# A table decoder built as a tree of blends and predicated copies, spread over other stages, and cross attention operands filled to 128 rows and 32 columns

## The chip, the cores and the metric

The kernel runs on one NeuronCore of a Trainium2 chip. The metric is the device time of one execution in microseconds (us); lower is better. All times below are in us unless another unit stands beside them. TensorE is called PE, VectorE DVE, ScalarE ACT, GpSimd POOL, and SP is the engine that issues the DMAs.

## The reference

A decoder layer on x of shape (2, 512, 1024), float32. Three blocks follow one another: self attention with 4-bit weights, a second block ("rat") with its own read, attention, write, read, gated product and write, and a feed forward product whose weights are looked up in a 16-entry table. Cut to what matters here:

```python
x = x + attn(layernorm(x))                  # 32 query heads, 8 key heads, head size 128
x = x + layer_forward(layernorm(x))
x = x + ffn(layernorm(x))

def layer_forward(hs):                      # hs: (2, 512, 256*4)
    o = attention(rat_read(hs, 3 outputs))  # 16 heads of size 16, causal, softmax
    hs = rat_write(hs, o)
    g, u = rat_read(hs, 2 outputs)
    return rat_write(hs, silu(g @ ctx[0].T) * (u @ ctx[1].T))

def dequant_kbit(qweight, lut, bit):        # bit = 4: qweight[p] holds bit p of each code
    for p in range(bit):
        idx |= ((qweight[p][:, :, None] >> shifts) & 1).reshape(O, I) << p
    return take_along_axis(lut, idx, axis=1)  # (1024, 1024), a table of 16 values per row
y = einsum('bsi,oi->bso', x, dequant_kbit(qweight, lut4, 4)) + bias
```

The reference takes an 8-bit version for rows of x whose norm is above 64; the normalised rows have a norm near 32, so both kernels compute the 4-bit one alone.

## The kernel before

There are 1024 tokens, cut into NT = 8 tiles of 128 rows; features are cut into KT = 8 tiles of 128. The program is a series of blocks, each with its own instruction list per engine, hand-written semaphores, and a meeting of all engines between two blocks. In order of time, with where each begins in the profiled execution:

- self attention (0 to 1209), then `make_constants` (1209.8), which loads small arrays through SP one after another and waits for them, `rope_angles` (1217.6) and `residual_norm` (1224.9). None of the first is touched.
- `rat_read` "r1" (1265): per tile PE transposes h (L909), multiplies it by a block-diagonal weight (L917), DVE takes statistics (L966, L969), runs a chain of six small operations for the inverse root (`rsqrt_newton`, L793 to L798) and scales (L959), PE transposes back (L933), ACT scales into `inT` (L993). DVE's list for tile i is: statistics of tile i, `finish` of tile i-1, then decoder work.
- `cross_attention` (1395.7): 8 groups of 4 heads. q and k of a group lie in `x_ring` as 64 rows (head size 16, four parts of high and low halves) plus 8 rows for the maxima, so 72 of 128 rows are used. PE multiplies k and q twice, once for the row maxima (`maxima`, L1239) and once for the exponentials (`scores`, L1264), each with a 128x128 mask product added, then by v (`weigh`, L1278) with 17 weight columns a head: 16 of v and one of ones for the sum. Groups are overlapped by a table of steps; ACT copies the maxima of a group into its q rows once (L1414).
- `rat_write` "w1" (1590): PE products with `odT`, ACT evacuates, then ACT forms a softplus over all tiles (abs, exp, log; the log is L1569), DVE waits for it (semaphore `l1`), and DVE, ACT and POOL update h tile by tile (L1595 to L1643).
- `rat_read` "r2" (1764), `mlp` (1894: 16 steps of two 128x512 products, SiLU on ACT, a product on DVE L1700), `rat_write` "w2" (2012), `final_norm` (2146), `feed_forward` (2187.6: 16 units of 8 products, L1910, an add on DVE L1923, output DMAs).

The table decoder (`Dequantiser`) makes the feed forward weights, one row tile o of 128x1024 at a time, o = 0 to 7, while other stages run. For each o DVE first builds the 4-bit codes (`codes`, L1822 to L1836), then for every table value v = 0 to 15 writes `(code == v) * lut[v]` (`pick`, L1848, 128x1024) into one of two buffers, and POOL adds each of v = 1 to 15 onto the sum (`add`, L1857). Pick v waits for add v-2, as there are two buffers. PE transposes the finished tile in two groups of four (`turn`, L1868) with a copy into `fT` behind each. Row tiles 0 and 1 are made in r1 (four picks per token tile), 2 and 3 in w1 ahead of DVE's wait for `l1`, 4 and 5 in r2, 6 and 7 in mlp (two picks per step). Turns stand in w1 (0, 1), at the head of r2 (2, 3), and in mlp (4, 5 at its head, 6 inside, 7 at its end).

Of the kernel before, what the change touches and what calls it, by code (L numbers as in the profile page):

```python
# [10 lines left out]
I32 = mybir.dt.int32  # L11
ALU = mybir.AluOpType
# [3 lines left out]
P = 128  # L16
# [841 lines left out]
def rat_read(nc, name, h, rw, gam, bet, n_out, ident, eps, half_mask, inT, deq, turn_o, make_o, fT=None, spill=()):  # L858
# [3 lines left out]
    with ExitStack() as ctx:  # L862
# [19 lines left out]
        def _(pool):  # L882
# [5 lines left out]
            for o in make_o:  # L888
                deq.add(pool, o)

        @block.sync
        def _(sp):
            deq.load(sp, make_o[0])
            for dst, src in spill:
                sp.dma_start(dst, src).then_inc(moved, 16)
            deq.load(sp, make_o[1])
            if spill:
                sp.wait_ge(moved, 16 * len(spill))

        @block.tensor  # L900
        def _(pe):
# [20 lines left out]
            def turn_y(i):  # L922
                pe.wait_ge(yn_done, n_out * (i + 1))
                if i == 0 and turn_o:
                    pe.wait_ge(deq.copied, 2 * (turn_o[-1] + 1))
# [11 lines left out]
            for o in turn_o:  # L937
                deq.turn(pe, o, p_t[0])
# [11 lines left out]
        def _(dve):  # L950
# [12 lines left out]
            for i in range(NT):  # L963
# [9 lines left out]
                for n in range(4 * i, 4 * i + 4):  # L973
                    deq.pick(dve, make_o[n // 16], n % 16)
# [3 lines left out]
        def _(act):  # L978
# [17 lines left out]
            for o in turn_o:  # L996
                deq.copy(act, o, p_t[0], fT)
# [85 lines left out]
def cross_attention(nc, inT, qkvT, swapT, cos_r, sin_r, mask, ident, ident_r, ident_bf, ring, o_all, kept):  # L1083
# [5 lines left out]
    with ExitStack() as ctx:  # L1089
# [8 lines left out]
        v_aug = sb("x_v", [P, NT, XNH, XHD + 1])  # L1098
# [65 lines left out]
        def _(pool):  # L1164
# [14 lines left out]
            pool.memset(v_aug[:, :, :, XHD:XHD + 1], 1.0).then_inc(ones, 1)  # L1179
            add(0)  # L1180
# [14 lines left out]
        def _(pe):  # L1195
# [72 lines left out]
            def weigh(g, stage):  # L1268
# [6 lines left out]
                for kt in PV_TILES[stage]:  # L1275
                    for j in range(GH):
                        u, c = [(u, c) for u, parts in enumerate(S_UNITS) for jj, k, c in parts if (jj, k) == (j, kt)][0]
                        ins = pe.matmul(p_w[32 * j:32 * j + XHD + 1, kt * P:S], v_aug[:, b * QT + kt, hg * GH + j, :],  # L1278
# [34 lines left out]
        def _(dve):  # L1313
# [51 lines left out]
            r8 = slice(ROWS, ROWS + 2 * GH)  # L1365
            dve.tensor_tensor(sel[r8], ident[r8, ROWS:ROWS + GH], ident[r8, ROWS + GH:ROWS + 2 * GH],
# [21 lines left out]
        def _(act):  # L1388
            def rows(g):
                act.activation(k_rows(g)[ROWS:], sel[ROWS:ROWS + 2 * GH].unsqueeze(2).to_broadcast([2 * GH, GH, S]),  # L1390
# [20 lines left out]
            def copy_max(g):  # L1411
                act.wait_ge(max_turned, g + 1)
                act.wait_ge(s_done, (g + 1) * STEP)
                act.activation(q_rows(g)[ROWS:], p_t[ROWS:ROWS + 2 * GH, :].unsqueeze(1).to_broadcast([2 * GH, GH, S]),  # L1414
# [16 lines left out]
            act.wait_ge(sel_made, 1)  # L1431
# [5 lines left out]
            act.wait_ge(ones, 1)  # L1437
# [15 lines left out]
def rat_write(nc, name, h, srcT, n_k, odT, bias_row, duT, du_b, ones, ident, src=None, fetch=(), prefetch=(), deq=None, turn_o=(), make_o=(), fT=None, ha=None):  # L1453


    with ExitStack() as ctx:
# [9 lines left out]
        bb = [sb(f"{name}bb{i}", [P, XH, 3]) for i in range(2)]  # L1466
# [6 lines left out]
        p_w = psum(name + "pw", [P, 512])  # L1473
# [4 lines left out]
        fetched = sem(name + "fetched")  # L1478
        block = ctx.enter_context(nc.Block())

        @block.sync
        def _(sp):
            for o in make_o[:1]:
                deq.load(sp, o)
            for dst, from_dram in prefetch:
                sp.dma_start(dst, from_dram).then_inc(fetched, 16)
            for o in make_o[1:]:
                deq.load(sp, o)
# [8 lines left out]
        def _(pe):  # L1497
# [32 lines left out]
            for i in range(NT + 2):  # L1530
# [4 lines left out]
                for o in turn_o[i:i + 1]:  # L1535
                    deq.turn(pe, o, p_w)
# [6 lines left out]
        def _(act):  # L1543
            for i in range(NT + 3):
# [30 lines left out]
        def _(dve):  # L1575
            link = Chain(dve, chain)
            for o in turn_o:
                deq.copy_by_vector(dve, o, p_w, fT)
            for o in make_o:
                for v in range(16):  # L1580
                    deq.pick(dve, o, v)
# [18 lines left out]
            def update(i):  # L1600
# [5 lines left out]
                dve.scalar_tensor_tensor(out=bb[j][:].rearrange("p (s r) c -> p s (r c)", r=RH),  # L1606
# [4 lines left out]
                link(dve.tensor_tensor(bb[j][:], bb[j][:], out.unsqueeze(2).to_broadcast([P, XH, 3]), ALU.mult))  # L1611
# [495 lines left out]
```

## Time and profile before

| | us |
|---|---|
| median of 3 runs | 2295.88 |
| lowest and highest | 2289.52, 2305.74 |
| the profiled execution, its own time | 2305.74 |
| its span in the trace | 2303.8 |

| engine | busy | share of the span | instructions |
|---|---|---|---|
| PE | 1675.4 | 73% | 6912 |
| DVE | 1445.7 | 63% | 2104 |
| POOL | 1041.9 | 45% | 657 |
| ACT | 785.2 | 34% | 1513 |

The profile's page gives the whole span; since every block has another limit, the views used below are cut to stretches. A windows row gives a stretch, its length, busy time with the number of instructions for PE, PE's weight loads, DVE, ACT and POOL, then TensorE's granted clock as a share of 2.4 GHz (1.00 is 2.4 GHz, 0.50 is 1.2 GHz), the DMA share and GB/s. A timeline row gives start, duration, engine, line, operation, output<-inputs, form and count, and in brackets the idle time before it and what ended it; a row of several instructions (x4) is merged.

### The profile page before, as it was taken

The numbers are of one execution on the slowest core, as the hardware profiler recorded it, in microseconds if no ns is written. First come the engines' busy times: TensorE is split into PE (matmuls) and PEld (weight loads), VectorE is DVE, ScalarE is ACT, GpSimd is POOL, SyncE is SP. The second block draws the span as 40 slices with busy tenths as digits, with TensorE's granted clock in tenths as the row PEclk, the third lists the DMA queues.
The fourth block names the chain that finished last, engine by engine and source line by source line (L and its number), as shares of the span: only waits on it lengthen the run. The fifth ranks groups of instructions, "written<-read, shape, count | busy, mean of one in ns | idle before, by whom it ended". The sixth has DMA issues, their size and how long they took to land. (4 is left out here: it accounts for less than half of the span.)

```text
span 2303.8 us, 23774 instructions
## 1 busy us (share of the span) xinstructions
PE 1675.4 (73%) x6912; PEld 1098.0 (48%) x6912; DVE 1445.7 (63%) x2104; ACT 785.2 (34%) x1513; POOL 1041.9 (45%) x657
## 2 busy tenths in 40 slices
PE   3599999999989999999972437998202428490299
PEld 3366666666656666666642434564102323150244
DVE  6488787877767777787756674443367654307800
ACT  2255455445445454455420222344201211013200
POOL 1255454444445444454430563100896767706530
PEclk9899999999999999999995657668655559695599
DMA  3010111111110110111002104332000000002001
GB/s 133 28 37 28 46 46 38 37 47 33 32 48 28 47 37 29 46 37 29 18 19 98 64 2 92 73 55 73 1 0 2 2 1 2 0 0 82 0 28 46
DMA packets 28039, 84.40 MB, mean 37 GB/s; under 512 B 5876, under 2 KB 7176, under 8 KB 27400
## 3 DMA queue, kind: packets, MB, share of 16 engines
q1 hardware_dynamic: 27912, 82.87, 12.0%
q8 instruction: 60, 0.98, 0.2%
q14 instruction: 67, 0.55, 0.1%
HBM read 70.27 MB, written 12.58 MB: 36 GB/s over the span
## 5 line engine op out<-in xcount | busy, mean ns | idle before, releaser
L602 POOL TENSOR_TENSOR prob<-prob,inv_total 128x512 f32<-128x512 f32 (+3 forms) x256 | 189.7, 745 | 400.9 <-DVE inv_total L537 400.9
L492 DVE SCALAR_TENSOR_TENSOR acc<-pj,sc_o,acc 128x1024 f32<-128x1024 f32 x232 | 293.7, 1278 | 99.3 <-PE pj L623 92.5
L492 DVE SCALAR_TENSOR_TENSOR q_acc<-pj,sc_q,q_acc 128x1024 f32<-128x1024 f32 x224 | 286.5, 1279 | 40.1 <-PE pj L623 32.0
L623 PE MATMUL pj<-ctx_hi,w_o 128*128 128x512 f32 x528 | 238.2, 451 | 28.5 <-DVE kv_acc L492 13.5
L623 PE MATMUL pj<-zT_hi,w_q 128*128 128x512 f32 x512 | 225.5, 440 | 2.5 <-DVE q_acc L492 2.0
L623 PE MATMUL pj<-ctx_lo,w_o 128*128 128x512 f32 x528 | 207.9, 394 | 0.0
L676 PE MATMUL ps<-kT,qT 128*128 128x512 f32 (+3 forms) x512 | 187.5, 449 | 26.3 <-issue 13.8
L623 PE MATMUL pj<-zT_lo,w_q 128*128 128x512 f32 x512 | 203.5, 397 | 0.0
L1857 POOL TENSOR_TENSOR d_w<-d_w,dm_pick 128x1024 f32<-128x1024 f32 x60 | 164.2, 2736 | 77.7 <-DVE dm_pick L1848 70.5
L435 ACT ACTIVATE prob<-ps,low_max 128x512 f32<-128x512 f32 (+3 forms) x256 | 134.3, 527 | 163.3 <-DVE low_max L530 149.2
L700 PE MATMUL pv<-probT,v 128*128 128x512 f32 (+3 forms) x512 | 169.6, 433 | 0.0
L623 PEld LDWEIGHTS pj<-ctx_hi,w_o 128*128 128x128 f32 x528 | 99.0, 188 | 116.6 <-DVE acc L492 47.2
L623 PE MATMUL pj<-zT_hi,w_kv 128*128 128x512 f32 x256 | 129.8, 507 | 22.0 <-ACT w_kv L371 12.8
L530 DVE TENSOR_REDUCE low_max<-ps 128x1 f32<-128x512 f32 (+3 forms) x256 | 122.1, 481 | 35.5 <-PE ps L679 35.5
L576 POOL TENSOR_TENSOR swapped<-swapped,sin_t 128x1024 f32<-128x1024 f32 x40 | 95.6, 2391 | 106.6 <-ACT swapped L383 106.6
L592 POOL TENSOR_TENSOR acc<-acc,spare 128x1024 f32<-128x1024 f32 x32 | 76.6, 2394 | 143.8 <-ACT spare L375 143.8
L425 ACT ACTIVATE probT<-pt 128x512 f32<-128x512 f32 (+3 forms) x256 | 111.3, 435 | 67.4 <-PE pt L690 65.7
L690 PE MATMUL pt<-ident,prob 128*128 128x128 f32 x640 | 116.6, 280 | 22.4 <-POOL prob L602 13.6
L676 PEld LDWEIGHTS ps<-kT,qT 128*128 128x128 f32 x512 | 94.1, 191 | 63.0 <-ACT prob L435 29.4
L1857 POOL TENSOR_TENSOR d_w<-d_w,acc 128x1024 f32<-128x1024 f32 x30 | 86.9, 2897 | 71.3 <-DVE acc L1848 67.3
L623 PEld LDWEIGHTS pj<-zT_hi,w_q 128*128 128x128 f32 x512 | 97.8, 191 | 41.7 <-issue 12.6
L690 PEld LDWEIGHTS pt<-ident,prob 128*128 128x128 f32 x640 | 73.1, 141 | 85.7 <-issue 45.2
(312 smaller groups left out, 3569.9 us busy)
## 6 DMA issues: line engine op xcount, KB each, us to landing
raw_o<-in_w_o SPq DMA_DIRECT2D x33, 512.0 KB, 3.6
raw_q<-in_w_q SPq DMA_DIRECT2D x32, 512.0 KB, 3.5
x_ring<-qk_kept SPq DMA_DIRECT2D x64, 128.0 KB, 4.7
ln_x<-in_x SPq DMA_DIRECT2D x8, 512.0 KB, 6.5
raw_kv<-in_w_k SPq DMA_DIRECT2D x8, 512.0 KB, 3.6
raw_kv<-in_w_v SPq DMA_DIRECT2D x8, 512.0 KB, 4.0
x<-in_x SPq DMA_DIRECT2D x8, 512.0 KB, 6.4
x_kept<-x SPq DMA_DIRECT2D x1, 4096.0 KB, 11.2
```

The lines of the kernel that those rows point to most:

```text
L425: act.activation(probT[:, b, 0:qt + 1, qt * P:(qt + 1) * P], pt[:, 0:(qt + 1) * P].rearrange("p (k c) -> p k c", c=P), ACT.Copy).then_inc( ...
L435: act.activation(prob[:, k % PROBS, 0:w], ps[n % 2][:, 0:w], ACT.Exp, bias=low_max[:, n:n + 1], scale=-1.0, accum_out=total[:, n:n + 1]).t ...
L492: dve.scalar_tensor_tensor(out=dst, in0=pj[slot][:], scalar=scale, in1=dst, op0=ALU.mult, op1=ALU.add).then_inc(evac_v, 1)
L530: dve.tensor_reduce(low_max[:, n:n + 1], ps[n % 2][:, 0:(qt + 1) * P], AX.X, ALU.min).then_inc(max_done, 1)
L576: pool.tensor_tensor(t2, t2, tab[:].unsqueeze(1).to_broadcast([P, B, S]), ALU.mult).then_inc(mul, 1)
L592: pool.tensor_tensor(acc[:, n, :], acc[:, n, :], spare[:], ALU.add).then_inc(spare_added, 1)
L602: pool.tensor_tensor(prob[:, k % PROBS, 0:w], prob[:, k % PROBS, 0:w], inv_total[:, n:n + 1].to_broadcast([P, w]), ALU.mult).then_inc(norm ...
L623: ins = pe.matmul(pj[slot][:, b * S:(b + 1) * S], lhs, part[:, b * S:(b + 1) * S], start=n == 0, stop=n == 1)
L676: pe.matmul(ps[n % 2][:, 0:w], qT[:, b * S + qt * P:b * S + (qt + 1) * P], kT[:, par, b * S:b * S + w], start=True, stop=False)
L690: ins = pe.transpose(pt[:, c * P:(c + 1) * P], prob[:, k % PROBS, c * P:(c + 1) * P], ident[:])
L700: ins = pe.matmul(pv[:, c * P:S], v[:, par, b * S + c * P:b * S + (c + 1) * P], probT[:, b, c, c * P:S], start=c == 0, stop=c == QT - 1)
L1857: pool.tensor_tensor(w, w, self.picks[v % 2], ALU.add).then_inc(self.summed, 1)
```

## The change

Two parts. The first is a new decoder. All code planes and table rows are loaded once, in `make_constants`. Codes are no longer built. A row tile is made in halves of 128x512 (h = 0 to 15), a half in four quarters. Bit 0 of the code becomes a number 0 or 1 (`low_bit`, two DVE operations), bits 1 to 3 become masks (`high_bits`, three). For each of the 8 pairs of table values ACT computes `low * (lut[2k+1] - lut[2k]) + lut[2k]` (`blend`); DVE then selects with seven predicated copies, a tree (`merge`). POOL has no part in it. r1 and r2 have no decoder work now; w1 has 8 quarters (o = 0), mlp 24 (o = 1 to 3), w2 8 (o = 4) and feed_forward 24 (o = 5 to 7). Turns 0 to 3 stand in mlp, 4 to 7 in feed_forward, whose units now run over the first 512 output columns for all tiles and then over the second, with 16 stores of half the size. The second part fills cross attention: q and k are used with all 128 rows (the rest zero) and v with 32 columns a head (15 zero).

```diff
-def rat_read(..., inT, deq, turn_o, make_o, fT=None, spill=()):
+def rat_read(..., inT, spill=()):
-            for o in make_o:
-                deq.add(pool, o)
-                for n in range(4 * i, 4 * i + 4):
-                    deq.pick(dve, make_o[n // 16], n % 16)
 def cross_attention
-        v_aug = sb("x_v", [P, NT, XNH, XHD + 1])
+        v_aug = sb("x_v", [P, NT, XNH, 2 * XHD])
-            return hq[g % RING][0:ROWS + 2 * GH]
+            return hq[g % RING][:]
-            return hk[g % RING][0:ROWS + 2 * GH]
+            return hk[g % RING][:]
+            pool.memset(v_aug[:, :, :, XHD + 1:], 0.0).then_inc(ones, 1)
-                        ins = pe.matmul(p_w[32 * j:32 * j + XHD + 1, kt * P:S], ...
+                        ins = pe.matmul(p_w[32 * j:32 * (j + 1), kt * P:S], ...
 def rat_write (ACT, inside the loop over tiles; DVE, ahead of the wait for l1)
+                for q in quarters[i:i + 1]:
+                    deq.blend(act, q)
-            for o in make_o:
-                for v in range(16):
-                    deq.pick(dve, o, v)
+            for q in quarters:
+                deq.merge(dve, q)
+            dve.wait_ge(deq.merged, 7 * (quarters[-1] // QUARTERS + 1))
 def mlp
+        turn_at = {1: 0, 9: 1, 14: 2}
                 act.activation(sg[n % 2][:], p_g[n % 3][:], ACT.Silu).then_inc(silu, 1)
+                for q in range(mlp_quarter(n), mlp_quarter(n + 1)):
+                    deq.blend(act, q)
                 dve.tensor_tensor(yT[:, m, b * S:(b + 1) * S], p_u[n % 3][:], ...
-                for v in (2 * (n % 8), 2 * (n % 8) + 1):
-                    deq.pick(dve, KT - 2 + n // 8, v)
+                for q in range(mlp_quarter(n), mlp_quarter(n + 1)):
+                    deq.merge(dve, q)
 class Dequantiser
+    def low_bit(self, dve, h):
+        t = self.low[h % 2]
+        if h >= 2:
+            dve.wait_ge(self.blended, 8 * (h - 1))
+        dve.tensor_tensor(t.rearrange("p (w b) -> p w b", b=32), self.words(h, 0), shift, ALU.logical_shift_right)
+        dve.tensor_scalar(t, t, 1, None, ALU.bitwise_and).then_inc(self.low_done, 1)
+    def high_bits(self, dve, h):
+        for n in range(3):
+            dve.tensor_tensor(self.mask[n].rearrange(...), self.words(h, n + 1), bit, ALU.bitwise_and)
+    def blend(self, act, q):
+        ...
+            if t == 1 and pair >= 2:
+                act.wait_ge(self.merged, 7 * h + pair - 1)
+            dst = self.pair[pair % 2] if t else (self.part[pair - 1] if pair else self.sum_of(h))
+            act.activation(dst, self.low[h % 2], ACT.Identity, bias=self.lut[:, o, 2 * k:2 * k + 1],
+                           scale=self.step[:, o, k:k + 1]).then_inc(self.blended, 1)
+    def merge(self, dve, q):
+        if pair == 0:
+            if q in STAGES:
+                self.low_bit(dve, h)
+            self.high_bits(dve, h)
+        dve.wait_ge(self.blended, 8 * h + 2 * pair + 2)
+        self.keep(dve, part[pair - 1] if pair else total, self.mask[0], self.pair[pair % 2])
+        if pair == 1:
+            self.keep(dve, total, self.mask[1], part[0])
+        if pair == 2 and QUARTERS * (h + 1) not in STAGES:
+            self.low_bit(dve, h + 1)
+        if pair == 3:
+            self.keep(dve, part[1], self.mask[1], part[2])
+            self.keep(dve, total, self.mask[2], part[1])
 def feed_forward
+        turn_at = {1: 4, 4: 5, 7: 6, NT: 7}
+            for u in range(UNITS):
+                g, i = u // NT, u % NT
+                if u in turn_at:
+                    deq.turn(pe, turn_at[u], p_w)
+                if u == NT:
+                    pe.wait_ge(deq.copied, 2 * KT)
+                if u >= 4:
+                    pe.wait_ge(added, u - 3)
 make_constants, loads
+   (pos[:], a["pos"]), (inv[:], a["inv"])] + deq.loads()      # 8 planes, 8 table rows
+            dve.wait_ge(loaded, 16 * len(loads))
+            deq.make_steps(dve)
```

What the lists of the engines show at the places that the prediction speaks of. In these rows `r1st` and `r1yn` are the statistics and the scaled output of the first read, `d_pick` a pick. DVE's list in r1, before, for one token tile:

```order
L966 BN_STATS r1st<-r1py 128x6 x3
L969 BN_AGGR r1mv<-r1st 128x2 x3
L793 RECIPROCAL r1r<-r1sd 128x3
L794 TENSOR_SCALAR r1t<-r1mv 128x3
L795 TENSOR_TENSOR r1t<-r1t,r1r 128x3
L796 TENSOR_TENSOR r1t<-r1t,r1r 128x3
L797 TENSOR_SCALAR r1t<-r1t 128x3
L798 TENSOR_TENSOR r1t<-r1t,r1r 128x3
L959 TENSOR_SCALAR r1yn<-r1py,r1mv,r1t 128x256 x3
L1848 TENSOR_SCALAR d_pick<-d_code,d_lut 128x1024 x4
```

Of the change the same list is these rows without the last one (with lines 958, 961 and 951 in the place of 966, 969 and 959), and then the next tile's statistics.

DVE's list at the first steps of mlp; `m_u` and `m_sg` are the two factors of a step's product, `dm_t` the decoder's working tiles, `d_w` the row tile that is made. Before:

```order
L1700 TENSOR_TENSOR acc<-m_u,m_sg 128x512
L1822 TENSOR_TENSOR d_x<-d_planes,d_shr 128x512
L1826 TENSOR_SCALAR d_x<-d_x 128x128 x4
L1828 TENSOR_TENSOR d_x<-d_x 128x128
L1829 TENSOR_TENSOR d_x<-d_x 128x128
L1830 TENSOR_TENSOR d_nib<-d_x 128x128
L1832 TENSOR_TENSOR dm_code<-d_nib,d_shj 128x1024
L1836 TENSOR_SCALAR dm_code<-dm_code 128x1024
L1848 TENSOR_SCALAR d_w<-dm_code,d_lut 128x1024
L1848 TENSOR_SCALAR dm_pick<-dm_code,d_lut 128x1024
L1700 TENSOR_TENSOR acc<-m_u,m_sg 128x512
```

and now:

```order
L1675 TENSOR_TENSOR acc<-m_u,m_sg 128x512
L1821 TENSOR_TENSOR dm_t<-d_planes,d_shift 128x512
L1825 TENSOR_SCALAR dm_t<-dm_t 128x512
L1832 TENSOR_TENSOR dm_t<-d_planes,d_bit 128x512 x3
L1859 COPY_PREDICATED d_w<-dm_t 128x512
L1675 TENSOR_TENSOR acc<-m_u,m_sg 128x512
L1859 COPY_PREDICATED dm_t<-dm_t 128x512
L1859 COPY_PREDICATED d_w<-dm_t 128x512
L1859 COPY_PREDICATED dm_t<-dm_t 128x512
L1821 TENSOR_TENSOR dm_t<-d_planes,d_shift 128x512
L1825 TENSOR_SCALAR dm_t<-dm_t 128x512
L1675 TENSOR_TENSOR acc<-m_u,m_sg 128x512
```

One or two quarters stand between two products, where two picks stood.

PE's list in feed_forward now, the whole of it; `o_p` are the output products, `o_pw` the transposes of a decoded row tile. Before, it was one row of 128 products, `o_p<-fT,zT`:

```order
L1936 MATMUL o_p<-fT,zT 128x512 x8
L1891 MATMUL o_pw<-ident,d_w 128x128 x8
L1936 MATMUL o_p<-fT,zT 128x512 x24
L1891 MATMUL o_pw<-ident,d_w 128x128 x8
L1936 MATMUL o_p<-fT,zT 128x512 x24
L1891 MATMUL o_pw<-ident,d_w 128x128 x8
L1936 MATMUL o_p<-fT,zT 128x512 x8
L1891 MATMUL o_pw<-ident,d_w 128x128 x8
L1936 MATMUL o_p<-fT,zT 128x512 x64
```

Four turns now stand among the products, the last of them ahead of the second half.

## Rows read from the trace of the kernel before

**Rows 1.** Windows: length; busy (count) PE, PEld, DVE, ACT, POOL; clock, DMA, GB/s.
```profile
1280.00:1395.00 115.00, 38.56 (x184) 36.33 (x184) 78.25 (x157) 24.84 (x65) 80.79 (x30) 0.58 0.00 1
...
1630.00:1701.00 71.00, 0.00 (x0) 0.00 (x0) 23.88 (x34) 8.58 (x5) 62.47 (x23) 0.50 0.00 1
...
1772.00:1893.00 121.00, 48.78 (x220) 44.61 (x218) 79.91 (x148) 24.63 (x56) 80.86 (x30) 0.51 0.00 1
1893.00:2006.00 113.00, 68.69 (x152) 29.87 (x152) 48.01 (x68) 14.86 (x25) 81.04 (x30) 0.82 0.01 2
...
2014.00:2079.00 65.00, 63.43 (x182) 33.99 (x180) 0.00 (x0) 9.23 (x25) 0.00 (x0) 0.89 0.08 31
```

**Rows 2.** Timeline, first read, one tile: start, us, engine, line, output<-inputs [idle before].
```profile
1274.03 1.09 DVE L966 BATCH_NORM_STATS2 r1st<-r1py 128x6 f32<-128x256 f32 x3 [9.27 <-PE r1py L917]
...
1313.07 1.08 DVE L966 BATCH_NORM_STATS2 r1st<-r1py 128x6 f32<-128x256 f32 x3
...
1315.61 2.24 DVE L796 TENSOR_TENSOR r1t<-r1t,r1r 128x3 f32<-128x3 f32 x1
...
1318.29 1.45 DVE L959 TENSOR_SCALAR r1yn<-r1py,r1mv,r1t 128x256 f32<-128x256 f32 x3
...
1320.91 3.53 PEld L917 LDWEIGHTS r1py<-r1wbd,r1hT 128*128 128x128 f32 x16
...
1326.97 1.09 DVE L966 BATCH_NORM_STATS2 r1st<-r1py 128x6 f32<-128x256 f32 x3
```

**Rows 3.** Timeline, residual norm: the same small chain with POOL idle.
```profile
1238.33 0.11 DVE L793 RECIPROCAL r_r<-r_sd 128x1 f32<-128x1 f32 x1
...
1239.43 0.81 DVE L842 TENSOR_SCALAR h<-x,r_mv,r_t 128x1024 f32<-128x1024 f32 x1
```

**Rows 4.** Windows in cross attention, 10 us each, columns as in rows 1.
```profile
1500.00:1510.00 10.00, 10.00 (x48) 6.60 (x47) 3.70 (x8) 2.39 (x4) 0.00 (x0) 0.50 0.00 0
...
1550.00:1560.00 10.00, 10.00 (x81) 6.66 (x80) 6.39 (x13) 5.60 (x11) 0.00 (x0) 1.00 0.59 82
```

**Rows 5.** Timeline, ScalarE, cross attention: the once-per-group copy of the maxima.
```profile
1439.37 1.87 ACT L1414 ACTIVATE x_ring<-x_pt 8x2048 fp32r<-8x2048 f32 x1 [15.80 <-PE x_pt L1252]
...
1532.88 1.87 ACT L1414 ACTIVATE x_ring<-x_pt 8x2048 fp32r<-8x2048 f32 x1 [1.46 <-PE x_pt L1252]
...
1547.18 1.87 ACT L1414 ACTIVATE x_ring<-x_pt 8x2048 fp32r<-8x2048 f32 x1 [0.57 <-PE x_pt L1252]
...
1559.82 1.87 ACT L1414 ACTIVATE x_ring<-x_pt 8x2048 fp32r<-8x2048 f32 x1 [0.58 <-PE x_pt L1252]
```

**Rows 6.** Timeline of the two writes around their last logarithm: first w1, then w2.
```profile
1635.12 2.23 ACT L1569 ACTIVATE w1e<-w1e 128x2432 f32<-128x2432 f32 x1
...
1763.06 0.96 DVE L1613 TENSOR_TENSOR h<-acc,w1bb 128x768 f32<-128x768 f32 x1 [1.68 <-POOL acc L1643]
...
2087.23 2.69 DVE L1583 SCALAR_TENSOR_TENSOR w2sp<-w2od,w2e 128x2432 f32<-128x2432 f32 x1 [83.65 <-ACT w2e L1569]
...
2145.01 0.96 DVE L1613 TENSOR_TENSOR h<-w2ha,w2bb 128x768 f32<-128x768 f32 x1 [1.68 <-POOL w2ha L1643]
```

**Rows 7.** Timeline, mlp: one pick waiting for POOL; the last transposes of the stage.
```profile
1990.89 0.75 DVE L1848 TENSOR_SCALAR dm_pick<-dm_code,d_lut 128x1024 f32<-128x1024 int32 x1 [2.23 <-POOL d_w L1857]
...
2010.11 1.12 PE L1868 MATMUL m_pw<-ident,d_w 128*128 128x128 f32 x4 [0.69 <-ACT fT L1880]
```

**Rows 8.** The chain that ended last: its long piece.
```profile
2187.59 112.36 PE o_p L1910 x256
```

**Rows 9.** Timeline, single operations that bound the new ones.
```profile
1213.50 0.43 SPq L1946 DMA_DIRECT2D inv<-in_inv  x1
...
1906.50 0.60 ACT L1693 ACTIVATE m_sg<-m_g 128x512 f32<-128x512 f32 x1 [4.01 <-PE m_u L1678]
...
1907.74 0.68 DVE L1822 TENSOR_TENSOR d_x<-d_planes,d_shr 128x512 int32<-128x512 int32 x1
...
2090.35 2.55 DVE L1588 RECIPROCAL w2rb<-w2nb 128x384 f32<-128x384 f32 x1
```

More of the change, by code:

```diff
@@ L1790, in __init__ @@
-        self.link = None
+        self.planes = sb("d_planes", [P, KT, 4, 32], I32)
+        self.lut, self.step = sb("d_lut", [P, KT, 16]), sb("d_step", [P, KT, 8])
+        self.shift, self.one, self.bit = (sb(f"d_{n}", [P, 32], I32) for n in ("shift", "one", "bit"))
+        self.w = [sb(f"d_w{i}", [P, D])[:] for i in range(2)]
+        self.low = self.mask = self.part = self.pair = None
+        self.made, self.bits, self.low_done, self.mask_done, self.blended, self.merged, self.turned, self.copied = (
+            sem(f"d_{n}") for n in ("made", "bits", "low", "mask", "blended", "merged", "turned", "copied"))
@@ L1792, in use, with borrow @@
+    def borrow(self, tiles):
+        self.low = [t.bitcast(I32) for t in tiles[0:2]]
+        self.mask = [t.bitcast(I32) for t in tiles[2:5]]
+        self.part, self.pair = tiles[5:8], tiles[8:10]
     def use(self, name, ctx, nc):
         sb, _, _ = scope(nc, ctx)
-        self.code = sb(name + "code", [P, D], I32)[:]
-        self.picks = [sb(f"{name}pick{i}", [P, D])[:] for i in range(2)]
-    def borrow(self, tiles):
-        self.code, self.picks = tiles[0].bitcast(I32), tiles[1:3]
+        self.borrow([sb(f"{name}t{i}", [P, HALF])[:] for i in range(10)])
@@ L1851, in add @@
-    def add(self, pool, o):
-        w = self.w[o % 2]
-        for v in range(1, 16):
-            pool.wait_ge(self.picked, 16 * o + v + 1)
-            if v > 1:
-                pool.wait_ge(self.summed, 15 * o + v - 1)
-            pool.tensor_tensor(w, w, self.picks[v % 2], ALU.add).then_inc(self.summed, 1)
+        pool.iota(self.shift[:], pattern=[[1, 32]], base=0, channel_multiplier=0).then_inc(self.made, 1)
+        pool.iota(self.one[:], pattern=[[0, 32]], base=1, channel_multiplier=0).then_inc(self.made, 1)
@@ L1926, in _ @@
+        @block.scalar
+        def _(act):
+            for u in range(NT + 1):
+                if u in turn_at:
+                    deq.copy(act, turn_at[u], p_w, fT)
+                if u < FFN_STEPS:
+                    for q in range(ffn_quarter(u), ffn_quarter(u + 1)):
+                        deq.blend(act, q)
         @block.sync
         def _(sp):
-            for i in range(NT):
-                sp.wait_ge(added, 2 * i + 2)
-                sp.dma_start(out_t[i], res[i % 2][:]).then_inc(stored[i % 2], 16)
@@ L1931, in _ @@
-            for i in range(2):
-                sp.wait_ge(stored[i], 16 * (NT // 2))
+            for u in range(UNITS):
+                g, i = u // NT, u % NT
+                sp.wait_ge(added, u + 1)
+                sp.dma_start(out_t[i][:, g * 512:(g + 1) * 512], res[u % 4][:]).then_inc(stored[u % 4], 16)
+            for i in range(4):
+                sp.wait_ge(stored[i], 16 * (UNITS // 4))
 def make_constants(nc, ident, ident_r, eps, mask, half_mask, ones, deq, loads):
```

240 lines of the change are left out of this document (106 added, 134 removed).

## The prediction

> **What bounds the kernel now.** I read the windows by stage first, and in each stage looked for the engine that is never free. Self attention (the first 1209 us) is not touched. In the first read [rows 1] PE has 38.6 us of work in 115, DVE 78.3 and POOL 80.8: nobody is full, so something goes back and forth. The timeline of one tile shows it [rows 2]: from the statistics of one tile to those of the next it is 13.9 us (1313.07 to 1326.97), and a step of the six small operations takes 2.24 us although it holds three numbers a row; POOL's additions run beside it. The second read has the same picture, and in w1 from 1630 to 1701 PE does nothing at all and POOL 62.5 us of additions [rows 1]. In mlp a pick waits 2.23 us for POOL [rows 7], and POOL is busy 81 of 113 us, PE 68.7. In four stages the decoder's pick and add loop is the bound. Feed forward is another thing: one chain of PE for 112.36 us [rows 8]. In cross attention PE is busy all the time, 10.00 of 10 us, in both stretches of rows 4, but with 48 products at a granted clock of 0.50 (1.2 GHz) in one and 81 at 1.00 (2.4 GHz) in the other. The maxima are copied once per group: 107.8 us from the first to the sixth copy (1439.37 to 1547.18, five intervals; the second to fourth copies are not shown) and 12.64 us for one interval at the full clock (1547.18 to 1559.82) [rows 5].
>
> **What a half tile costs now.** DVE: `low_bit` and the three masks are five 128x512 integer operations, the nearest row 0.68 [rows 9], so 3.4. Seven predicated copies of 128x512 are not in the trace. From below: a two-input operation of that size, 0.68; not under half of it, as none of the rows has two 32-bit inputs faster. From above, were it two passes, 1.3; the far bound is the slowest row of DVE, the reciprocal, 2.55 for 384 elements, 3.4 for 512 [rows 9]. I take 0.66, the mask and the source being two inputs like those of the 0.68 row: 4.6, so 8.0 a half, 2.0 a quarter. ACT: eight blends at the 0.60 of a 128x512 activation [rows 9], 4.8, beside DVE: it can run one quarter ahead (`pair` has two buffers), so DVE sets the pace.
>
> **Stage by stage, against the profiled execution (2305.74; span 2303.8 and 1.9 around it).**
>
> *Constants, +6.* 16 more DMAs on SP, 0.43 each and a little between them [rows 9], 7.4; the last, small one lands sooner than `qkvT` did, and DVE adds two small operations.
>
> *First read, -58.* Without picks and POOL a tile's chain is: statistics 1.1, aggregates some 0.3, small chain 1.1 (1238.33 to 1239.43 with POOL idle [rows 3]), scaling 1.45 [rows 2]: 4.1 in all. Then six transposes, 1.12 for four [rows 7], so 1.5, then the next products, 3.53 [rows 2]. That is 9.1 at 1.2 GHz; with PE's part halved 6.7. The stage has been at 0.58 [rows 1]; no row tells how often the denser one will be at 1.00, so I take 8.3, between the two. First statistics at 1274.0 as before [rows 2], the second 3.6 later (no transposes back yet), six tiles at 8.3 give 1327, and 10 for the last two `finish` and their evacuation 1337, against 1395.
>
> *Cross attention, -30.* Two of the five intervals hold two late projections each, 16 records of 0.44 (112.36 / 256 [rows 8]), 7.0. At the full clock the five are 5 x 12.64 + 2 x 7.0 = 77.2 against 107.8 [rows 5], -30.6. Does filling rows raise the clock? PE-bound work with all 128 rows is at 0.89 in w2 [rows 1]; the 72-row work of rows 4 sits at 0.50 with no idle time, and later the same work sits at 1.00. Filled, it is like w2's. I take it with 2 in 3. The fill's own cost is small: one more memset on POOL of 1920 elements while it would wait for ACT and DVE, and 32 weight columns instead of 17 under running products.
>
> By the Trainium skill, TensorE: Matmul & The Clock Gate, section "HAM oscillation — how this bites in real kernels", it is idle gaps between bursts that lower the clock, and keeping PE fed keeps it up. By that rule the fill changes nothing, which is the first rival below; the 0.50 beside 10.00 busy us [rows 4] speaks against the rule here.
>
> *w1, -70.* The 8 quarters take 16 of DVE and 10 of ACT inside the 45 us in which PE makes the products, so the wait for `l1` becomes the late one: the logarithm ends at 1637.35 [rows 6]. The two turns at its head go (-4), the blends may hold up evacuations (+2). From there w2, which has no decoder, shows the rest: 2087.23 to 2145.97, 58.7 [rows 6]. So 1694 against 1764.0. The cover is those 45 us; at 3.4 a copy two halves cost 54 and 9 come out.
>
> *Second read, -65.* Two outputs: chain 3.2, four transposes 1.12, products 3.5: 7.8, or 5.5 at full clock; I take 7.1. The two turns at its head go (-4). First statistics 1773, the second at 1776.5, six tiles 1819, tail 8: 1827 against 1893.
>
> *mlp, -43.* Per step PE 8 records of 0.44, 3.5; DVE the product 0.69 and 1.5 quarters, 3.7. 16 steps 59, start 6 (PE at half clock), the three inner turns 5 (PE waits for an ACT copy queued behind blends), the last turn 4: 74, from 1893 to 1968, against 2011. Behind DVE's merges waits the next product, behind that PE (three buffers).
>
> *w2, 0.* 16 us of DVE and 10 of ACT where DVE has 0.00 and ACT 9.2 in 65, PE 63.4 [rows 1].
>
> *Feed forward, +12.* Four turns of about 2 each in PE's chain, 8; and the decoder has 6 halves, 48, and seven adds, 5, with POOL's bias additions slowing DVE at first (+7): 60, where PE reaches the seventh unit after 57. ACT's copy of turn 6 stands behind its last blends, so PE waits 3 or 4.
>
> Sum: 6 - 58 - 30 - 70 - 65 - 43 + 0 + 12 = -248, that is 2058. The profiled execution is the highest of three, 10 over the median. I do not take 10 off: if the spread comes from how long cross attention sits at half clock, the fill removes it with the rest.
>
> **The rivals.**
>
> *The fill does not move the clock* (zero rows may not count as work, or idle time is what matters): cross attention stays as it was, 2058 + 30 = 2088. For it: within one stage the clock changed with no change of operands [rows 4]. Against it: only the 72-row stage sits low while full.
>
> *A predicated copy costs two passes*, 1.2: a half costs 3.8 more. w1 and w2 hide it; mlp and feed forward have 6 halves each and show it, +23 each: 2104. For it: the output must keep what was there. Against: writing under a mask needs no read of it.
>
> *Slower than before:* the copies run at the reciprocal's rate, 3.4. A half is 27.2, 19.2 more; 12 halves in mlp and feed forward +230, w1 +9: 2297, the median of before. It is slower from about 3.5 a copy on. Only one kind of operation on DVE goes so slowly, and that divides; I give it 2 in 100.
>
> **How the numbers follow.** The forecast (copy near 0.66, clock up) has 0.55, from 2032 (both reads at full clock, -20; cross attention free of its slow start too, -6) to 2078 (reads at half clock +11, longer hand-offs between ACT and DVE +9). No clock gain 0.27, about 2075 to 2104. Two passes 0.13, with 2104 in the middle. Slower or no change 0.02, and 0.03 for something else. The range 2032 to 2104 takes in nearly all of the first two and half of the third, 8 in 10. About 1% (23 us) is what a measurement of this kernel can tell from no change; only the slow copy gets there: faster 0.97, same 0.01, slower 0.02.
>
> **What would show each step.** In the changed profile: statistics of consecutive tiles 6.7 to 9.1 apart in the reads; w1 from its logarithm to its last write of h 58.7; COPY_PREDICATED of 128x512 at 0.66; the clock of cross attention above 0.9, its maxima copies 12.6 apart; mlp about 74 long with no engine waiting for POOL; feed forward 124 with PE's longest wait at the third turn. The forecast is wrong if DVE is over 90% busy in mlp and PE waits for it, if cross attention shows 0.5 again, or if blends wait for merges so that ACT and DVE alternate: then a quarter costs 3.2 (both added) in place of 2.0, and 48 of them 58 us more.

## The result, and the profile after

| | before | after |
|---|---|---|
| median | 2334.48 (12 runs) | 2087.77 (12 runs) |
| lowest and highest | 2289.52, 2336.85 | 2078.48, 2101.33 |
| the profiled execution, its own time | 2305.74 | 2086.63 |
| its span | 2303.8 | 2084.7 |

The ratio is 0.909, 95% interval 0.906 to 0.913: faster by 9%. The kernel before has two times, 2280 to 2306 in a few runs and 2331 to 2338 in most (one lay between, at 2314); the ratios in this document compare with the shorter ones (the last one counts the 2314 among them), and the profiled execution is one of those too. Between the two medians of the table lie 247.

The page after, busy time of each engine over the span:

```profile
span 2084.7 us, 23697 instructions
...
PE 1640.7 (79%) x6912; PEld 1079.7 (52%) x6912; DVE 1394.4 (67%) x2087; ACT 876.2 (42%) x1645; POOL 713.9 (34%) x538
```

POOL fell from 1041.9 to 713.9, DVE only from 1445.7 to 1394.4, and ACT took up 91 more. By stage (from its first work to that of the next):

| stage | before | after | difference | forecast |
|---|---|---|---|---|
| constants | 7.8 | 13.7 | +5.9 | +6 |
| first read | 130.6 | 75.4 | -55.2 | -58 |
| cross attention | 194.7 | 172.4 | -22.3 | -30 |
| w1 | 174.0 | 99.5 | -74.5 | -70 |
| second read | 129.5 | 69.2 | -60.3 | -65 |
| mlp | 118.3 | 85.7 | -32.6 | -43 |
| w2, final norm | 175.4 | 175.5 | 0 | 0 |
| feed forward | 116.2 | 136.0 | +19.8 | +12 |
| sum | | | -219 | -248 |

The windows by stage, columns as in [rows 1]: first read, second read, mlp, cross attention after its projections, feed forward.

```profile
1280.00:1346.00 66.00, 40.95 (x216) 38.26 (x214) 29.86 (x120) 27.20 (x70) 0.00 (x0) 0.71 0.02 8
...
1620.00:1687.00 67.00, 50.01 (x224) 45.84 (x224) 23.00 (x96) 24.37 (x57) 0.29 (x2) 0.50 0.00 0
1688.00:1773.00 85.00, 67.49 (x160) 30.49 (x158) 56.78 (x88) 48.67 (x73) 0.00 (x0) 0.88 0.00 0
...
1949.00:2085.00 136.00, 118.97 (x288) 53.43 (x287) 71.71 (x88) 39.58 (x56) 20.55 (x8) 0.95 0.08 31
1440.00:1500.00 60.00, 59.51 (x490) 38.79 (x489) 36.60 (x71) 38.16 (x57) 5.40 (x3) 1.00 0.48 67
```

POOL's 80 us in each read and in mlp are gone. Cross attention runs at 1.00 with 490 products in 60 us, where [rows 4] had 48 in 10 at 0.50 and 81 in 10 at 1.00. The second read is at 0.50 throughout.

One tile of the first read, the timeline (it answers to [rows 2]):

```profile
1292.93 1.09 DVE L958 BATCH_NORM_STATS2 r1st<-r1py 128x6 f32<-128x256 f32 x3 [4.99 <-PE r1py L913]
...
1294.87 0.16 DVE L796 TENSOR_TENSOR r1t<-r1t,r1r 128x3 f32<-128x3 f32 x1
...
1295.47 1.45 DVE L951 TENSOR_SCALAR r1yn<-r1py,r1mv,r1t 128x256 f32<-128x256 f32 x3
...
1297.58 3.39 PEld L913 LDWEIGHTS r1py<-r1wbd,r1hT 128*128 128x128 f32 x16
...
1301.24 1.09 DVE L958 BATCH_NORM_STATS2 r1st<-r1py 128x6 f32<-128x256 f32 x3 [4.33 <-PE r1py L913]
```

The small operation takes 0.16 in place of 2.24, and the next tile's statistics come 8.31 later in place of 13.9. The rest of the old 13.9 shows in the timeline before, behind the scaling that [rows 2] has at 1318.29:

```profile
1319.65 1.41 DVE L1848 TENSOR_SCALAR d_pick<-d_code,d_lut 128x1024 f32<-128x1024 int32 x2
...
1321.12 3.56 PE L917 MATMUL r1py<-r1wbd,r1hT 128*128 128x96 f32 x16
...
1323.30 0.75 DVE L1848 TENSOR_SCALAR d_pick<-d_code,d_lut 128x1024 f32<-128x1024 int32 x1 [2.25 <-POOL d_w L1857]
...
1326.30 0.75 DVE L1848 TENSOR_SCALAR d_pick<-d_code,d_lut 128x1024 f32<-128x1024 int32 x1 [2.25 <-POOL d_w L1857]
```

PE has the next tile's products ready at 1324.68, but the statistics of that tile start at 1326.97, with no idle time, behind the fourth pick, and two picks have waited 2.25 each for POOL. Now DVE has nothing to do there and waits for PE, 4.33 to 5.00 a tile.

ACT's copies of the maxima, once per group (it answers to [rows 5]):

```profile
1388.62 1.87 ACT L1405 ACTIVATE x_ring<-x_pt 8x2048 fp32r<-8x2048 f32 x1 [11.96 <-PE x_pt L1241]
...
1412.06 1.87 ACT L1405 ACTIVATE x_ring<-x_pt 8x2048 fp32r<-8x2048 f32 x1 [4.01 <-PE x_pt L1241]
...
1436.42 1.87 ACT L1405 ACTIVATE x_ring<-x_pt 8x2048 fp32r<-8x2048 f32 x1 [1.46 <-PE x_pt L1241]
...
1449.66 1.87 ACT L1405 ACTIVATE x_ring<-x_pt 8x2048 fp32r<-8x2048 f32 x1 [0.56 <-PE x_pt L1241]
...
1475.22 1.87 ACT L1405 ACTIVATE x_ring<-x_pt 8x2048 fp32r<-8x2048 f32 x1 [0.56 <-PE x_pt L1241]
```

Five intervals take 86.6, against 107.8. From the third copy on they are 12.8 to 13.2 apart (12.6 was forecast), but the first two intervals, 23.4 and 24.4, are not the 19.6 of the sum. PE's timeline there:

```profile
1432.49 0.79 PE L1228 MATMUL x_ps<-x_ring 128*128 128x512 f32 x1 [5.31 <-DMA x_ring<-qk_kept]
1433.08 0.33 PE L1229 MATMUL x_ps<-ident_bf,mask 128*128 128x128 bf16 x1
```

PE stands 5.31 waiting for a transfer into `x_ring`, and its mask products then take 0.33 in place of 0.23 until 1437.7: half clock again. In the profile before, PE had no wait for these transfers.

The second step of mlp, the timeline:

```profile
1696.68 0.81 ACT L1854 ACTIVATE d_w<-dm_t,d_lut,d_step 128x512 f32<-128x512 int32 x1 [1.82 <-DVE dm_t L1825]
...
1698.11 0.57 ACT L1897 ACTIVATE fT<-m_pw 128x512 f32<-128x512 f32 x1
...
1698.74 1.12 PE L1891 MATMUL m_pw<-ident,d_w 128*128 128x128 f32 x4 [4.07 <-ACT fT L1897]
```

And the head of feed forward:

```profile
1948.65 20.90 POOL L1921 TENSOR_TENSOR acc<-acc,bias 128x1024 f32<-128x1024 f32 x8 [22.41 <-POOLq L1682]
...
1951.03 2.81 DVE L1821 TENSOR_TENSOR do_t<-d_planes,d_shift 128x512 int32<-128x512 int32 x1 [5.32 <-POOL acc L1921]
...
1956.25 8.34 DVE L1832 TENSOR_TENSOR do_t<-d_planes,d_bit 128x512 int32<-128x512 int32 x3
...
1964.62 2.75 DVE L1859 COPY_PREDICATED d_w<-do_t 128x512 f32<-128x512 int32 x1
...
1967.41 0.81 ACT L1854 ACTIVATE do_t<-do_t,d_lut,d_step 128x512 f32<-128x512 int32 x1 [7.41 <-DVE d_w L1859]
1968.13 0.58 ACT L1897 ACTIVATE fT<-o_pw 128x512 f32<-128x512 f32 x1
...
1968.76 1.12 PE L1891 MATMUL o_pw<-ident,d_w 128*128 128x128 f32 x4 [10.35 <-ACT fT L1897]
```

In mlp PE's second four transposes wait 4.07 for ACT's copy of the first four, which stands in ACT's list behind a SiLU and blends, and these behind DVE's `low_bit`. In feed forward the same wait is 10.35, and behind it stands something else: DVE's shift takes 2.81 where it takes 0.68 elsewhere, three masks 8.34 in place of 1.9, a predicated copy 2.75 in place of 0.74, as long as POOL adds the bias (1948.65 to 1969.6).

### The profile page after: what moved, and what is told of

The parts are those of the page before. It is cut to its first block and busy times, and to the rows that moved or that the text cites. A ratio compares the mean times of both kernels' runs of the same rounds, so it can differ in the third digit from the quotient of the medians.

```text
span 2084.7 us, 23697 instructions
## 1 busy us (share of the span) xinstructions
PE 1640.7 (79%) x6912; PEld 1079.7 (52%) x6912; DVE 1394.4 (67%) x2087; ACT 876.2 (42%) x1645; POOL 713.9 (34%) x538
## 5 line engine op out<-in xcount | busy, mean ns | idle before, releaser
L676 PE MATMUL ps<-kT,qT 128*128 128x512 f32 (+3 forms) x512 | 187.6, 449 | 26.1 <-issue 13.7
L623 PEld LDWEIGHTS pj<-zT_hi,w_q 128*128 128x128 f32 x512 | 97.8, 191 | 41.7 <-issue 12.8
L1936 PE MATMUL o_p<-fT,zT 128*128 128x512 f32 x256 | 115.0, 610 | 1.6 <-PEq L1682 0.9
L623 PEld LDWEIGHTS pj<-ctx_lo,w_o 128*128 128x128 f32 x528 | 99.7, 189 | 16.4
```

Source lines behind the costliest of these rows:

```text
L623: ins = pe.matmul(pj[slot][:, b * S:(b + 1) * S], lhs, part[:, b * S:(b + 1) * S], start=n == 0, stop=n == 1)
L676: pe.matmul(ps[n % 2][:, 0:w], qT[:, b * S + qt * P:b * S + (qt + 1) * P], kT[:, par, b * S:b * S + w], start=True, stop=False)
L1936: ins = pe.matmul(po[u % 4][:], zT[:, k, i * P:(i + 1) * P], fT[:, k, g * 512:(g + 1) * 512], start=k == 0, stop=k == KT - 1)
```

## The experiments

Each kernel is the changed one with one edit, unless said otherwise; times are medians, and the changed kernel's twelve lie between 2078.48 and 2101.33.

### The fill: taken out, alone, by halves

The edit of the first is the change's own cross attention diff turned round; the second is the kernel before with that diff alone. The third keeps of it only

```diff
-            return hq[g % RING][0:ROWS + 2 * GH]
+            return hq[g % RING][:]
-            return hk[g % RING][0:ROWS + 2 * GH]
+            return hk[g % RING][:]
```

with the zero rows of `sel`, the fourth only the 32 columns of v. (The expectation of the third speaks of 72 rows of q and k; its edit gives them 128.)

> The changed kernel with cross attention as it was before (72 rows of operands, 17 columns of v); the decoder is the new one. Theory A (the fill lifts the clock inside cross attention): the stage, 172.4 us long in the changed kernel's profile, goes back to about 195 with stretches of full PE work at a granted clock of 0.50, and the kernel from 2087.8 to about 2110, or more if the stage stays at half clock longer. Theory B (the clock there follows from what ran before, the first read now being denser, or from idle gaps): the stage stays within 5 us of 172 and the kernel within 5 us of 2088.

> The kernel before with the fill alone; its old decoder stays. Theory A: cross attention falls from 194.7 to about 172 with no full stretch at 0.50 after the projections, the kernel by 22 us or more (if cross attention at half clock is what makes 2334 out of 2296 in other runs of the kernel before, by up to 60, and the times scatter less). Theory B: within 5 us of the kernel before.

> The changed kernel with the operands of the scores filled to 128 rows, but v back to 17 columns. The scores' products have q and k as operands with 72 rows; the products with v have 128 rows but use 17 of 32 columns per head. If rows alone decide the clock: within 4 us of 2087.8. If both are needed: between this and the kernel of e1, some 2095 to 2110.

> The changed kernel with v filled to 32 columns, the score operands back at 72 rows. If rows decide: the same as e1 (about 2110). If columns decide: within 4 us of 2087.8.

| kernel | median | lowest, highest | ratio to before | cross attention in its profile |
|---|---|---|---|---|
| decoder alone | 2140.57 | 2137.10, 2144.89 | 0.934 (0.928 to 0.939) | 230.9 |
| fill alone | 2281.15 | 2274.93, 2284.47 | 0.995 (0.991 to 0.998) | 175.1 |
| rows only | 2087.72 | 2082.48, 2091.35 | 0.910 (0.905 to 0.915) | 171.7 |
| columns only | 2137.36 | 2092.05, 2142.67 | 0.925 (0.906 to 0.944) | 184.9 |

(Cross attention is counted as in the table by stage: 194.7 before, 172.4 in the changed kernel.) The windows of the kernel with the decoder alone:

```profile
1440.00:1460.00 20.00, 20.00 (x97) 11.88 (x95) 7.08 (x14) 7.73 (x11) 1.80 (x1) 0.50 0.37 53
...
1540.00:1560.00 20.00, 20.00 (x99) 12.01 (x96) 3.57 (x8) 9.40 (x14) 0.00 (x0) 0.50 0.00 1
```

From 1440 to 1560 PE is busy 20.00 of 20 us in each window, with 91 to 99 products, at 0.50, and it stays there almost to the end of the stage. That is more than theory A had put at 195 and 2110: the fill is worth 58.5 in the stage, and 53 in the medians (2140.6 to 2087.8). On the kernel before it gives 0.995, 12 us or so against the shorter times; against the median of its seventeen runs here, 2334.6 to 2281.2, it is 53 again, and all twelve runs with the fill lie within 10 us. Theory A holds, and filled rows are enough: rows alone give 2087.72, the changed kernel's time, so columns add nothing beside them.

With columns alone the six runs lie at 2092, 2105 and four times 2137 to 2143; the profile, that of the run at 2092, has the window from 1440 to 1460 at 0.50 and the one from 1480 at 1.00. Whether the columns had a part in those two runs is open, as the kernel before, with 72 rows and 17 columns, has short times too.

So with 72 rows the clock rose late or not at all, and how late differs from run to run; with 128 rows every profile has it at 1.00 through the last four groups. Why it rises at all with 72 rows no run here shows. That the longer times of the kernel before are a cross attention that stays at half clock is argued from this, not shown: no profile of a run at 2334 was taken, but the mean granted clock of those runs is 0.825 to 0.828, against 0.840 to 0.849 in the short ones.

### What made the reads slow before

```diff
+            for n in range(24):
+                if n:
+                    pool.wait_ge(extra, n)
+                pool.tensor_tensor(scratch[:], h[:, n % NT, :], h[:, n % NT, :], ALU.add).then_inc(extra, 1)
```

> The changed kernel with 24 additions of 128x1024 on POOL beside each of the two reads, on data that nobody waits for. Contention theory (a good part of what the reads gained is that POOL no longer runs beside DVE): the small operation on three numbers a row goes back from 0.16 to about 2.2 while POOL runs, and the tiles go from 8.3 to 9.0 apart to 13 or 14, as before. Rival (the reads gained because the 64 picks left DVE): tiles stay under 10 apart.

The timeline of its first read:

```profile
1272.90 47.23 POOL L892 TENSOR_TENSOR r1scratch<-h 128x1024 f32<-128x1024 f32 x24
...
1297.06 1.09 DVE L963 BATCH_NORM_STATS2 r1st<-r1py 128x6 f32<-128x256 f32 x3 [5.00 <-PE r1py L918]
...
1298.60 1.84 DVE L794 TENSOR_SCALAR r1t<-r1mv 128x3 f32<-128x3 f32 x1
...
1300.47 0.17 DVE L795 TENSOR_TENSOR r1t<-r1t,r1r 128x3 f32<-128x3 f32 x1
1300.67 1.74 DVE L796 TENSOR_TENSOR r1t<-r1t,r1r 128x3 f32<-128x3 f32 x1
1302.45 0.17 DVE L797 TENSOR_SCALAR r1t<-r1t 128x3 f32<-128x3 f32 x1
1302.65 1.73 DVE L798 TENSOR_TENSOR r1t<-r1t,r1r 128x3 f32<-128x3 f32 x1
...
1310.86 1.09 DVE L963 BATCH_NORM_STATS2 r1st<-r1py 128x6 f32<-128x256 f32 x3 [4.99 <-PE r1py L918]
```

With no pick on DVE, tiles are again 13.80 apart (1297.06 to 1310.86), and once POOL is done, 8.98; in the second read they are 11.6 to 11.8 apart beside the additions, where the kernel before had 13.45. It was run once, 2117.35. So POOL's additions beside DVE's small chain do slow a tile, and the rival in its plain form (tiles under 10 apart) falls. But the match with the old 13.9 is a coincidence. These 24 additions stand one behind the other and hold up three operations of each chain (1.84, 1.74 and 1.73), which takes 5.97; before, POOL often waited for a pick, the chain had one operation of 2.24 and one of 0.78, and took 3.83, against 1.14 with POOL idle. That is 2.7 of the old tile. Another 2.3 are the picks themselves: PE was done at 1324.68 and the statistics began at 1326.97, behind the fourth pick. 8.97, one of the two distances of the changed kernel, and these two make 14.0, against 13.9. In the second read the same sum is 7.63, 3.1 and 2.8, which makes 13.5, as measured. So the loop took a tile's time in two ways, about half each: POOL's additions beside the small chain, and DVE's picks, with their waits for POOL, ahead of the next statistics. The second half is read from the rows; no run has the picks alone.

The rows of this run tell how POOL holds DVE up: a slow operation and a quick one take turns, and the two with their gaps make 1.98, the length of one addition (47.23 / 24 = 1.97). The statistics (1.09) and the scaling, which read PSUM, are not slowed. The Trainium skill, "SBUF — State Buffer", section "SBUF: two separate sides", says that VectorE and GpSimd share one pair of ports, held for a whole instruction by whoever began, and that a VectorE instruction needs it when it has two inputs in SBUF (against a GpSimd instruction that reads SBUF) or runs in a two-port mode; the other then stands still. The trace agrees, 1.74 for an operation on two SBUF inputs that takes 0.16 alone.

### Feed forward and the turns

The first leaves out the eight bias additions, and so the output lacks the bias; the second gives the turns two PSUM banks (its edit is shown, without the allocations); the third has both banks and the additions moved into the final norm, each after its tile is normalised. (The turn that the expectations place in the third unit is the first turn, ahead of the second unit.)

```diff
-            if u:
-                pe.wait_ge(self.copied, u)
+            if u >= 2:
+                pe.wait_ge(self.copied, u - 1)
-                ins = pe.transpose(pt[:, k * P:(k + 1) * P], ...)
+                ins = pe.transpose(pt[g][:, k * P:(k + 1) * P], ...)
```

> The changed kernel without the eight bias additions of feed forward (the output lacks the bias). Contention theory (DVE's first operations there run some four times slower because POOL's 20.9 us of 128x1024 additions run beside them): the first shift of feed forward starts at once instead of after 5.3 us and takes 0.7 instead of 2.81, the masks 1.9 instead of 8.3; PE's wait of 10.35 in the third unit's turn falls to 3 or less, feed forward from 136.0 to 124 to 128, the kernel to about 2078. Rival (ScalarE's order is the cause: the copy of a turn stands behind blends): DVE is quick again, but PE still waits over 7 us there and the kernel gains under 4.

> The changed kernel with two PSUM banks for the turns of mlp and feed forward, so that the second four transposes need not wait for ScalarE's copy of the first four. PE's waits of 4.07, 2.67 and 3.55 in mlp go: mlp 85.7 to about 74, the kernel to some 2076. In feed forward the 10.35 goes too, but the next decoded tile is ready only at its old time, so PE waits there instead and the stage gains 0 to 3. Rival: the waits only move to the next product, because ScalarE's silu stands behind the same blends, and mlp gains under 4.

> The changed kernel with both mends: two banks for the turns, and the bias additions moved from feed forward to the end of POOL's list in the final norm (each after the normalised tile has been made). If contention and the shared bank are what feed forward and mlp lose: mlp about 74, feed forward 120 to 124, final norm 41.3 to 45, the kernel 2056 to 2066. If DVE's decoder is the bound there: feed forward stays at 130 or more and the kernel over 2070.

| kernel | median | lowest, highest | mlp | final norm | feed forward |
|---|---|---|---|---|---|
| changed | 2087.77 | 2078.48, 2101.33 | 85.7 | 38.9 | 136.0 |
| no bias additions | 2070.78 | 2067.08, 2072.61 | 85.1 | 38.9 | 124.1 |
| two banks | 2058.07 | 2044.85, 2077.91 | 69.4 | 38.9 | 129.1 |
| two banks, bias moved | 2059.46 | 2053.09, 2077.54 | 69.1 | 45.8 | 120.9 |

(Final norm from its first statistics.) Without the additions, the timeline of feed forward's head:

```profile
1940.64 0.69 DVE L1821 TENSOR_TENSOR do_t<-d_planes,d_shift 128x512 int32<-128x512 int32 x1 [2.97 <-PEq L1682]
...
1941.71 1.89 DVE L1832 TENSOR_TENSOR do_t<-d_planes,d_bit 128x512 int32<-128x512 int32 x3
...
1950.96 0.66 PE L1891 MATMUL o_pw<-ident,d_w 128*128 128x128 f32 x4 [0.69 <-ACT fT L1897]
```

The shift takes 0.69, the masks 1.89, PE's wait is 0.69 in place of 10.35, and feed forward is 124.1, 8 longer than before the change, which is what the sum has for the four turns alone. The contention theory holds. Two banks give mlp 16.3, more than the 11.7 expected: the three waits make 10.3, and two stretches at half clock, 6.5 beside the first wait and 3.5 beside the third, go too; in feed forward PE waits 6.4 for the decoded tile instead, and the stage still gains 7. The waits of PE in feed forward, that kernel (total, times, longest):

```profile
PE o_pw L1891 <- DVE d_w L1859: 6.4, 2, 5.1
```

In the median the kernel is 30 below the changed one. Its profile is that of the quickest of four runs that lie 33 apart, 42 below the changed kernel's profile: mlp and feed forward are 23 of that, the first read and cross attention 6 and 7, which the edit does not touch, so they are scatter and not its gain. Moving the additions gives feed forward 8.2 and costs the final norm 6.9, where they run beside the same small chain: within the scatter it is worth nothing. Contention moved is not contention removed.

### The order of SyncE's loads

```diff
-            for r in range(4, 8):
+            for r in range(4, 6):
                 store(r)
-            for g in range(RING, NG):
+            sp.wait_ge(e_done, N_S)
+            load(RING)
+            for r in range(6, 8):
+                store(r)
+            for g in range(RING + 1, NG):
```

> The changed kernel with one move in SyncE's list of cross attention: the loads of the fourth head group are issued after the sixth store instead of after the eighth. In the changed profile they start at 1422.66, right behind the last store at 1422.24, and PE then waits 5.31 us for them (1426 to 1432) and runs at half clock for some 5 us after. If the queue order is the cause, the wait goes, the third interval between copies of the maxima falls from 24.4 to 18 to 20, and the kernel gains 5 to 8, to about 2081. If the ring buffer's release is what is late, nothing changes.

The median is 2076.55 (2075.05 to 2083.18). The wait for the transfer is gone, the interval of 24.4 between two copies of the maxima (the second interval, not the third) is 17.3 (1414.36 to 1431.64), and the stage falls from 172.4 to 163.8: SyncE's queue was the cause. The two copies in its timeline:

```profile
1414.36 1.87 ACT L1409 ACTIVATE x_ring<-x_pt 8x2048 fp32r<-8x2048 f32 x1 [4.01 <-PE x_pt L1245]
...
1431.64 1.87 ACT L1409 ACTIVATE x_ring<-x_pt 8x2048 fp32r<-8x2048 f32 x1 [0.56 <-PE x_pt L1245]
```

The median fell by 11; it alone would prove little, as the times of the changed kernel lie 23 apart.

### The clock and the order of the reads

The first adds, ahead of the second read's transposes back, six products that nobody reads; the second moves one call in DVE's list:

```diff
+                    if n_out == 2:
+                        for n in range(6):
+                            pe.matmul(p_t[1][:, 0:P], ident[:], ident[:], start=True, stop=True)
```

```diff
             for i in range(NT):
+                if i:
+                    finish(i - 1)
                 dve.wait_ge(ydone, i + 1)
                 ...
                 ins.then_inc(var_ready, 1)
-                if i:
-                    finish(i - 1)
```

> The changed kernel with six more 128x128 products (identity by identity, into a bank that nobody reads) in each tile of the second read, where PE waits for DVE. Theory A (PE is at half clock in the reads because of the idle time between its pieces): the granted clock of the second read rises from 0.50 towards 1.00, its tiles come from 7.6 to about 6 apart, the kernel gains 6 to 12. Theory B (the clock there stays at 0.50 for another reason): the products cost their own time, tiles 7.6 to 8.5 apart, the kernel 0 to 6 slower.

> The changed kernel with one move in DVE's list of the reads: a tile is scaled before the statistics of the next one, so that DVE's small chain runs beside PE's products and not between them. PE would then be the bound: at half clock 16 products, eight and four or six transposes, 6.5 to 7.0 a tile, in place of 7.6 and 8.3 to 9.0: the two reads 15 to 25 us shorter together, the kernel 2063 to 2073. If ScalarE's root then stands behind its copies and DVE waits for it, tiles stay where they are.

Windows of the second read, first the kernel with PE's gaps filled, then the one with the early scaling:

```profile
1630.00:1680.00 50.00, 39.53 (x291) 37.38 (x291) 23.04 (x96) 22.60 (x55) 0.00 (x0) 0.84 0.00 1
```

```profile
1590.00:1640.00 50.00, 35.82 (x227) 31.83 (x228) 25.30 (x98) 24.55 (x58) 4.65 (x10) 0.74 0.00 1
```

Filling the gaps lifts the stretch from 0.50 to 0.84; from the third tile on, tiles are 5.60 apart (7.63 in the changed kernel), and the stage falls from 69.2 to 57.4. The kernel has 2079.64 (2077.96 to 2091.50), which alone would not tell it from the changed one. Theory A holds here: in the second read it is idle time that keeps the clock down, as the Trainium skill, "TensorE: Matmul & The Clock Gate", section "HAM oscillation — how this bites in real kernels", has it; the trace agrees, 0.50 with gaps and 0.84 with most of them filled. The second kernel adds no product and has fewer gaps, and its stretch is at 0.74. In cross attention the same rule is not enough, since 120 us without a gap stayed at 0.50 with 72 rows.

The early scaling gives 2035.20 (2026.84 to 2057.01), 53 below the changed kernel, twice what was expected: tiles come 4.37 apart in the first read and 3.62 in the second. I had PE at half clock as the bound there; with the gaps gone the clock rises as well, and DVE is the bound, with a wait of 0.36 to 0.48 a tile for ACT's root.

### All three mends

Two banks, the early loads and the early scaling together.

> The changed kernel with three mends together: two banks for the turns, the fourth group's loads issued earlier, and the reads' scaling ahead of the next statistics. The reads gain 25.3 and 25.5 (their stages in the profile of the kernel with that move alone), mlp 16.3 and feed forward 7 (two banks), cross attention 5 to 8. If the stages are independent, 2087.8 - 51 - 23 - 7 = about 2007. If the gains share a cause (the granted clock of a stage carried into the next), 2015 to 2030.

2003.91 (2001.67 to 2010.39), ratio 0.871 (0.865 to 0.876): 84 below the changed kernel; the gains of the parts sum to 82 by their stages and to 93 by their medians. This beats both kernels.

## Why the prediction was right or wrong

The time, 2087.77, is 30 above the forecast and inside the range. It lies on the number of the first rival, 2088, but that is luck: the fill did move the clock. That the medians differ by 247 and the sum said 248 is luck too, as the sum was made against an execution of 2305.74. Against that execution the gain is 219. The stages were the right ones; what failed is the size of five terms, all too favourable, 33 together, less 4 in w1. The largest is mlp.

- **mlp, -43, was -33.** The step "the three inner turns 5" failed: PE waited 4.07, 2.67 and 3.55, 10.3, and ran at half clock beside the first and the third; two banks took 16.3 out.
- **Cross attention, -30, was -22.** That filled rows raise the clock, held at 2 in 3, was right, by the runs with and without them. The term mis-sized was "two of the five intervals hold two late projections each", 19.6 each: they took 23.4 and 24.4. The second has the transfer that half clock had hidden, put behind the last stores in SyncE's queue; moving it gave the stage 8.7. The first was not at the full clock, 0.84 and 0.65 in the windows 1390 to 1400 and 1400 to 1410, and what holds it there is open. Against the median of the kernel before the fill is worth 53, not 30: the profile that I summed against was one in which the clock rose by itself. The remark that the fill would remove the spread was right.
- **Feed forward, +12, was +20.** The term "POOL's bias additions slowing DVE at first (+7)" was mis-sized in two ways. DVE lost 13 (its first predicated copy comes 16.0 after the stage begins, and 3.0 without the additions), and it struck not the eighth unit but the first turn, where ACT's copy waits for blends that wait for DVE: 10.35 of PE's idle time.
- **The reads, -58 and -65, were -55 and -60.** The chain was right (8.3 a tile taken, 8.3 to 9.0 measured), but the second read was at 0.50 throughout, and 7.1 a tile was taken, 7.6 measured. That the pick and add loop was the bound was right: it held a tile of the first read up by 2.7 in the small chain and by 2.3 behind its picks.
- **w1, -70, was -74.** The logarithm ends 40.4 after the stage begins (1559.10), not the 45 of the sum. The loop of 58.7 (58.8 measured), the +6 of the constants and w2 at 0 were right.
- **The predicated copy**, 0.66 taken, is 0.74; a blend 0.80 in place of 0.60, both without effect in w1 and w2. The rivals of two passes and of a reciprocal's rate fell.

## What to carry to other kernels

An engine that is off the critical path can still set the pace of another through what they share: look for a small operation that takes far longer in one stage than in another (2.24 in [rows 2], where in [rows 3] the whole chain takes 1.1), and ask what runs beside it. When an instruction starts late with no idle time before it, look at what stood ahead of it in its own list: half of what the reads lost was there. When an experiment brings the old time back, compare its rows with the old ones before the cause is called found. When PE is busy all the time at half clock, look at how many rows its operands have before looking for gaps; when it has gaps, order the other engines' lists so that they close, which pays twice. Before a stage is made quicker, list the transfers and copies that only its slowness hid.

## What was not expected of the hardware

- With operands of 72 rows PE stayed at 1.2 GHz through 120 us without idle time; with 128 rows, 56 of them zeros, it reached 2.4 GHz in every run profiled. Beside filled rows, filling the weight's columns from 17 to 32 did nothing that can be measured (2087.72 and 2087.77).
- While POOL adds 128x1024 numbers, an operation of DVE from SBUF to SBUF can take about as long as the addition, whatever its own size: 1.74 for three numbers a row beside additions of 1.97, 2.75 for a predicated copy of 512 beside additions of 2.6 (20.90 / 8).
- A second small thing: ACT's blend, which reads integers, takes 0.80 for 128x512, where its copy of floats takes 0.60.
